# Four cross-attention layers on eight cores: output products next to the scores, a new order of the last steps, and keys, values and queries copied by ScalarE alone

## The chip, the cores and the metric

The kernel runs as one launch on the 8 cores of one Trainium2 chip. Each core takes 2 of the 16 batch elements and works alone; nothing is exchanged. The metric is the device time of the slowest core, in microseconds, the median of several runs.

## What is computed

x is (16, 256, 256) and ctx is (16, 77, 512), all fp32. Four attention layers follow each other, each on the output of the one before:

```
layer 0:   q = rmsnorm(x) @ wq      16 heads of 16; k, v = ctx @ wk, wv with 4 shared heads
           x = x + softmax(q k^T / 4) v @ wo
layer 1-3: q = x @ Wq; k, v = ctx @ Wk, Wv      16 heads of 64
           logits = q k^T / 8 + col_bias        (-20 (1 - mask) on four token columns)
           x = x + softmax(logits) v @ Wo + bo
```

## The kernel before

Everything of a core (512 tokens, 154 keys) stays in SBUF. x is held transposed, channels on partitions. In layers 1 to 3 the values are first multiplied with Wo, head by head; that product is called u, so that the output is a sum over heads of probabilities times u, gathered straight into out_ps. To keep fp32 precision at a faster rate of TensorE, x, Wq, u and the transposed probabilities are split into a hi part (a cast by ScalarE) and a lo part (the difference, by VectorE, or by POOL for x and Wq), and each product is made of three.

The unit of work is a step: 128 tokens and 8 heads, so 8 steps a layer and 32 in all. A step k of a layer is batch element, half of the heads and token half (`where(k)`). Its parts are: `scores` (TensorE, line 514, two PSUM banks of four, by turns), `shift` (VectorE: maximum L820, subtraction L825), `exp` (ScalarE L730), `norm` (VectorE: sum L832, reciprocal L834; then POOL multiplies, L960 and L963), `turn` (TensorE transposes the probabilities of 4 pairs, L559) and, for every two steps, `rest` (L566, the last 13 keys of each head). Two steps form a group s; `attend(s, c)` (L607) is its output product for channel half c, 15 products of 256 columns. `result` (VectorE, L843) adds out_ps and the bias to x when both groups of a batch element are in.

Beside them run the jobs that make the operands: `k` and `v` (L458, 4 each a layer, two head pairs at a time), `q` (L471, two head pairs for one batch element), `u` (L487, two jobs, called swapped 0 and 1, for a batch element and half of the heads), `u_rest` (L501), and in layer 0 `q0`, `k0`, `v0`, `turn0`, `pv0` (head products) and `project0` (L620). All but the scores, attend and project0 write to `work`, three PSUM banks handed out by turns in the order of the jobs: job n takes bank n mod 3, and `begin` (L407) makes TensorE wait until job n - 3 is copied out. hi_done counts ScalarE's copies and lo_done VectorE's. A k, v or q job is copied in halves, first by ScalarE (L687, L690, L694, L710), then by VectorE (L789, L792, L796, L812), which waits for hi_done. A u, u_rest, turn or rest job is copied by ScalarE as its hi part (L698) and then subtracted by VectorE for its lo part (L802).

The order is written out by hand. `program_order` (L70) and `last_steps` (L159) give one list of steps, and every engine walks the whole list and does its own share of each entry in that order; an engine is a strict queue. `fill(l, k)` names the jobs placed in step k ahead of and behind its norm. In an even step of layers 1 to 3 the list is: turn and rest of earlier steps, scores, both output products of the group four steps back, exp, norm, u, and then the results, u_rest, the next turn. x of the next layer needs, behind the results, `x_parts`: x_hi on ScalarE (L734), then x_lo on POOL (L980); a q job waits for it. SP loads weights (a chunk of 1 MB of keys or values weights when the jobs of the chunk two back are done, Wq, Wo) and stores the four results.

`keys_named` and `keys_suppressed` (L886, L895) are small VectorE tables for the column bias of the next layer. They hang on scores 4 and 5 of each layer.

The tail (`last_steps`) is the rest of layer 3 from scores 5 on: its last u jobs stand behind scores 6 and 7, the last softmax is normalised by POOL, and both channel halves of the last sum are in out_ps, so both results wait for the last product (L837).

Of the kernel before, what the change touches and what calls it, by code (L numbers as in the profile page):

```python
# [28 lines left out]
P = 128  # L29
# [40 lines left out]
def program_order():  # L70
# [18 lines left out]
    def fill(l, k):  # L89

        if l == LAYERS:
            return [], []
        if l == 0:
            return [
                ([], some(0, "q0", 1) + some(0, "v0", 0)),
                ([], some(1, "k", 0)),
                ([], some(1, "k", 1)),
                ([], some(1, "k", 2) + some(1, "wq", 0)),
                ([], some(1, "k", 3) + some(1, "wq", 1)),
                ([], some(1, "v", 0)),  # L100
                ([], some(1, "v", 1)),
                (some(1, "v", 2), q(1, 0, 0, 1) + some(1, "v", 3)),
            ][k]
        if l == LAYERS - 1:
            return [
                ([], u(l - 1, 1, 1) + q(l, 0, 2, 3)),
                (some(l, "v", 1), some(l, "v", 2)),
                ([], u(l, 0, 0)),
                (some(l, "v", 3), q(l, 1, 0, 1) + some(l, "u_rest", 0)),
                ([], u(l, 0, 1)),  # L110
            ][k]
# [14 lines left out]
    for n in range(LAYERS * STEPS - 3):  # L126
# [12 lines left out]
        order += scores + turns + parts if l == 0 else turns + parts + scores  # L139
        parts = []  # L140
        attends = before >= 0 and before % QT == 0
        lb, s = before // STEPS, before % STEPS // QT
        if attends:
            shares = [(lb, "attend", (s, c)) for c in range(CT)] if lb else [(0, "pv0", s)]

            order += shares
# [12 lines left out]
def last_steps(l):  # L159


    def step(kind, *i):
        return [(l, kind, j) for j in i]

    def u(m):
        return [(l, "u", (1, m, swapped)) for swapped in range(2)]

    return (
        step("scores", 5) + step("q", (1, 2), (1, 3)) + step("turn", 3) + step("rest", 1) + step("exp", 5)
        + step("norm", 5)  # L170
        + step("scores", 6) + step("turn", 4) + step("attend", (1, 0)) + step("exp", 6) + step("norm", 6)
        + u(0) + step("u_rest", 1) + step("attend", (1, 1)) + step("result", 0)
        + step("scores", 7) + step("turn", 5) + step("rest", 2) + step("exp", 7) + step("norm", 7)
        + u(1) + step("attend", (2, 0)) + step("turn", 6, 7) + step("rest", 3) + step("attend", (2, 1))
        + step("attend", (3, 0), (3, 1)) + step("result", 1))
# [5 lines left out]
SCALAR_ALONE = ("v0", "turn0", "pv0")  # L181
SECOND = {step: n for n, step in enumerate(s for s in JOB if s[1] not in SCALAR_ALONE)}
BY_JOB = list(JOB)

# [6 lines left out]
def build(nc, keys_in, scaled_in, queries_in, values_in, wkv, wq, wo, masks, tokens, out_dram):  # L191
    with ExitStack() as ctx:
# [130 lines left out]
        attended = sem("attended")  # L323
        x_new = sem("x_new")
# [20 lines left out]

        def couple(l, kind, i):
            return bank((l, kind, i))[:, 0:2 * KEYS].rearrange("p (j b n) -> p j b n", j=2, b=CB)

# [57 lines left out]
        def _(pe):  # L406
# [69 lines left out]
            def u_jobs(l, b, m):  # L476

                out = [begin((l, "u", (b, m, swapped))) for swapped in range(2)]
                pe.wait_ge(lo_done, SECOND[l, "v", 2 * m + 1] + 1)
# [13 lines left out]
            def u_rest_job(l, b):  # L493
                out = begin((l, "u_rest", b))
                if b == 0:
                    pe.wait_ge(wo_in, 16 * l)
                    pe.wait_ge(lo_done, SECOND[l, "v", COUPLES - 1] + 1)
# [16 lines left out]
            def score(l, k):  # L514
# [8 lines left out]
                elif k % QT == 0:  # L523

                    pe.wait_ge(lo_done, max(SECOND[l, "q", (b, 2 * m + 1)], SECOND[l, "k", 2 * m + 1]) + 1)
# [26 lines left out]
            def turn(l, k):  # L552
                out = begin((l, "turn", k))
                n = l * STEPS + k
                pe.wait_ge(normed, n + 1)
# [6 lines left out]
            def rest(l, s):  # L562
                out = begin((l, "rest", s))
                for q in range(QT):
# [26 lines left out]
            def attend(l, s, c):  # L591

                b, m = s // 2, s % 2
                if c == 0:
# [3 lines left out]
                    if m == 0:  # L598

                        pe.wait_ge(x_new, l * CB + b)  # L600
                cs = slice(c * P, (c + 1) * P)
                for t in range(HT):
# [3 lines left out]
                    for i, (up, pp) in enumerate(((u_hi, pT_hi), (u_hi, pT_lo), (u_lo, pT_hi))):  # L606
                        last = nc.tensor.matmul(out_ps[:, c, :], up[:, b, m * HT + t, cs], pp[s % 2][:, t, :],  # L607
                                                start=(m == 0 and c == 0 and t == 0 and i == 0),
                                                stop=(m == 1 and c == CT - 1 and t == HT - 1 and i == 2))
# [51 lines left out]
        def _(act):  # L661
# [20 lines left out]
            def first_values(l, i):  # L682
# [4 lines left out]
                nc.scalar.copy(vt[:, 2 * i, :], bank((l, "v", i))[:, 0:KEYS])  # L687
                for t in range(2):
                    at = slot_of(0, t) * REST
                    last = nc.scalar.copy(vr[0:HD, 2 * i + t, :, at:at + REST], ps[0:HD, t, :, MAIN:SK])  # L690
                last.then_inc(hi_done, 1)

            def first_keys(l, i):
                nc.scalar.mul(kt[l % 2][:, 2 * i, :], bank((l, "k", i))[:, 0:KEYS], SCALE).then_inc(hi_done, 1)  # L694
# [5 lines left out]
            def first_half(l, kind, i):  # L700
# [5 lines left out]
                elif kind == "q0":  # L706
                    ins = nc.scalar.copy(q0_sb[:, i, 0:SQ], ps[:, 0:SQ])
                else:
                    b, i = i
                    ins = nc.scalar.copy(q_sb[:, 2 * i, tokens_of(b)], ps[:, 0:SQ])  # L710
# [41 lines left out]
            for l, kind, i in ORDER:  # L752
                if kind in JOBS:
                    act.wait_ge(filled, JOB[l, kind, i] + 1)
                    if kind == "k":
                        first_keys(l, i)
                    elif kind == "v":
                        first_values(l, i)
                    elif kind in ("k0", "q0", "q"):
# [17 lines left out]
        def _(dve):  # L777
# [6 lines left out]
            def second_values(l, i):  # L784

                if (l, i) == (1, 0):
                    dve.wait_ge(zeroed, 2)
                ps = couple(l, "v", i)
                nc.vector.tensor_copy(vt[:, 2 * i + 1, :], bank((l, "v", i))[:, KEYS:2 * KEYS])  # L789
                for t in range(2):  # L790
                    at = slot_of(1, t) * REST
                    last = nc.vector.tensor_copy(vr[HD:P, 2 * i + t, :, at:at + REST], ps[HD:P, t, :, MAIN:SK])  # L792
                last.then_inc(lo_done, 1)

            def second_keys(l, i):
                nc.vector.tensor_scalar(kt[l % 2][:, 2 * i + 1, :], bank((l, "k", i))[:, KEYS:2 * KEYS], SCALE, None,  # L796
                                        ALU.mult).then_inc(lo_done, 1)

# [5 lines left out]
            def second_half(l, kind, i):  # L804

                ps = bank((l, kind, i))[:, SQ:2 * SQ]
                if kind == "q0":
                    dst = q0_sb[:, i, SQ:2 * SQ]
                else:
                    b, i = i  # L810
                    dst = q_sb[:, 2 * i + 1, tokens_of(b)]
                nc.vector.tensor_copy(dst, ps).then_inc(lo_done, 1)  # L812
# [22 lines left out]

            def result(l, b):
                dve.wait_ge(attended, l * CB + b + 1)  # L837
                for c in range(CT):
                    xc = x[:, c, tokens_of(b)]
                    if l == 0:  # L840
                        last = nc.vector.tensor_tensor(xc, out_ps[:, c, :], xc, ALU.add)
                    else:
                        last = nc.vector.scalar_tensor_tensor(xc, out_ps[:, c, :], bo_sb[:, l - 1, c:c + 1], xc,  # L843
# [60 lines left out]
            for l, kind, i in ORDER:  # L904
# [5 lines left out]
                elif (l, kind, i) in SECOND:  # L910
# [3 lines left out]
                    if kind == "k":  # L914
                        second_keys(l, i)
                    elif kind == "v":
                        second_values(l, i)
                    elif kind in ("q0", "q"):
# [5 lines left out]
                elif kind == "scores":  # L924
# [7 lines left out]
                    elif l + 1 < LAYERS and i == 4:  # L932
                        keys_named(l + 1)
                    elif l + 1 < LAYERS and i == 5:
                        keys_suppressed(l + 1)
                elif kind == "norm":
                    totals(l, i)
                elif kind == "result":
# [3 lines left out]
        def _(pool):  # L942
            def normalise(l, k):

                n = l * STEPS + k
                pool.wait_ge(recips, n + 1)
# [4 lines left out]
                if l == 0:  # L951
# [4 lines left out]
                p = probs[n % 4]  # L956
                e = ex[n % 3][:].rearrange("p (s t n) -> p t s n", s=2, n=SK)
                r = recip[n % 3][:].rearrange("p (s t) -> p t s", s=2)
                main = p[:, 0:HP * P].rearrange("p (t s n) -> p t s n", s=2, n=MAIN)
                nc.gpsimd.tensor_tensor(main, e[:, :, :, 0:MAIN], r.unsqueeze(3).to_broadcast((P, HP, 2, MAIN)),  # L960
                                        ALU.mult)
                for s in range(2):
                    last = nc.gpsimd.tensor_tensor(  # L963
                        p[:, HP * P:PFLAT].rearrange("p (t n) -> p t n", n=SLOT)[:, :, s * REST:(s + 1) * REST],
                        e[:, :, s, MAIN:SK], r[:, :, s:s + 1].to_broadcast((P, HP, REST)), ALU.mult)
# [138 lines left out]
```

## Time and profile before

| | us |
|---|---|
| median of 3 runs (240.45 to 256.72) | 240.66 |
| the profiled execution | 239.22 |
| its span on the slowest core (core 2) | 237.5 |
| spans of the eight cores | 236.3 to 237.5 |
| TensorE busy | 222.6 (94%) |
| VectorE busy | 157.8 (66%) |
| ScalarE busy | 96.5 (41%) |
| POOL busy | 75.2 (32%) |

The span runs from the first to the last instruction of a core; the time of an execution holds a little more. PE is TensorE, PEld its weight loads, DVE VectorE, ACT ScalarE, POOL GpSimd, SP SyncE. L12 is line 12 of the kernel before. The times in a chain are counted from the start of the span. A wait for several semaphores is put down to the one that came last.

### The profile page before, as it was taken

Reading aid. Unit: us, or ns where it says so; the run is one execution under the profiler, and the core shown is the slowest. Engines: PE = TensorE matmul, PEld = TensorE weight load, DVE = VectorE, ACT = ScalarE, POOL = GpSimd, SP = SyncE. Lnnn points to the kernel's source line nnn. Section 1 sums busy time; section 2 is a strip of 40 time slices with the busy share of each in tenths; the row PEclk is TensorE's granted clock in tenths of the full one; section 3 lists DMA queues with packets and bytes.
Section 4 is the critical chain, followed back from the end, with each engine's and each line's share of the span. In section 5 each row is a group of like instructions: output and inputs, shape, how many; then the busy total and the mean of one; then the engine's idle time right before and its main releaser. Section 6 shows DMA issues by size and latency. Waiting matters only on the chain.

```text
span 237.5 us, 6110 instructions; the slowest of 8 cores (236.3 to 237.5 us)
## 1 busy us (share of the span) xinstructions
PE 222.6 (94%) x2592; PEld 192.2 (81%) x2592; DVE 157.8 (66%) x310; ACT 96.5 (41%) x212; POOL 75.2 (32%) x124
## 2 busy tenths in 40 slices
PE   7899997999799999899999999999999989999794
PEld 6577785798479889699899688996998979886594
DVE  0379898545676657885475766677655869569951
ACT  2424864335533336432442532446224334336340
POOL 6342563321234024821202332353402222122220
PEclk9999999999979999999999999999999999999999
DMA  6990446507300400013247600050314000000101
GB/s 167 271 335 36 179 127 229 179 0 217 141 3 0 179 3 0 3 29 150 58 149 262 244 3 0 3 179 0 110 70 161 18 3 3 1 3 3 44 0 47
DMA packets 3819, 21.44 MB, mean 90 GB/s; under 512 B 452, under 2 KB 976, under 8 KB 1488
## 3 DMA queue, kind: packets, MB, share of 16 engines
q1 hardware_dynamic: 3744, 21.03, 26.5%
q8 instruction: 21, 0.34, 0.6%
q14 instruction: 6, 0.05, 0.1%
q10 hardware_dynamic: 48, 0.01, 0.0%
HBM read 20.52 MB, written 0.52 MB: 89 GB/s over the span
## 4 chain that ended last, share of the span: by engine, by line
PE 68%; DVE 20%; ACT 4%; DMA 3%; issue 2%; POOL 1%; SPq 0%; DVEq 0%; ACTq 0%
PE work L458 17%; PE out_ps L607 17%; PE work L471 15%; PE work L487 4%; PE scores L546 4%; DVE ex L825 3%; DVE top L820 3%; DVE total L832 3%; DVE u_lo L802 3%; DMA x<-queries_in 3%; PE work L559 2%; PE out_ps L620 2%; DVE pT_lo L802 2%; PE scores L541 2%; DVE x L843 2%
## 5 line engine op out<-in xcount | busy, mean ns | idle before, releaser
L960 POOL TENSOR_TENSOR probs<-ex,recip 128x512 f32<-128x512 f32 x24 | 25.5, 1062 | 106.2 <-DVE recip L834 106.2
L458 PE MATMUL work<-k_words,wkv_sb 128*128 128x154 f32 x384 | 55.0, 297 | 0.9 <-DVE u_lo L802 0.5
L458 PEld LDWEIGHTS work<-k_words,wkv_sb 128*128 128x128 f32 x384 | 51.1, 189 | 3.6 <-DVE u_lo L802 0.9
L607 PE MATMUL out_ps<-pT_hi,u_hi 128*128 128x256 f32 x120 | 35.2, 293 | 0.0
L607 PE MATMUL out_ps<-pT_lo,u_hi 128*128 128x256 f32 x120 | 33.9, 282 | 0.0
L607 PE MATMUL out_ps<-pT_hi,u_lo 128*128 128x256 f32 x120 | 33.8, 282 | 0.0
L832 DVE TENSOR_REDUCE total<-ex 128x8 f32<-128x616 f32 x32 | 25.4, 794 | 12.1 <-ACT ex L730 9.2
L730 ACT ACTIVATE ex<-ex 128x616 f32<-128x616 f32 x24 | 17.2, 718 | 29.8 <-DVE ex L825 29.8
L471 PE MATMUL work<-x_hi,wq_hi 128*128 128x256 f32 x96 | 28.5, 296 | 0.6 <-ACT vr L690 0.6
L825 DVE TENSOR_TENSOR ex<-scores,top 128x616 f32<-128x616 f32 x32 | 25.6, 800 | 3.1
L802 DVE TENSOR_TENSOR u_lo<-work,u_hi 128x512 fp32r<-128x512 f32 x30 | 19.3, 679 | 12.3 <-ACT u_hi L698 12.3
L471 PE MATMUL work<-x_lo,wq_hi 128*128 128x256 f32 x96 | 27.1, 282 | 0.0
L471 PE MATMUL work<-x_hi,wq_lo 128*128 128x256 f32 x96 | 27.1, 282 | 0.0
L820 DVE TENSOR_REDUCE top<-scores 128x8 f32<-128x616 f32 x32 | 25.3, 791 | 2.2 <-PE scores L546 1.5
L802 DVE TENSOR_TENSOR pT_lo<-work,pT_hi 128x512 fp32r<-128x512 f32 (+1 forms) x36 | 20.4, 597 | 6.2 <-ACT pT_hi L698 6.1
L607 PEld LDWEIGHTS out_ps<-pT_hi,u_hi 128*128 128x128 f32 x120 | 22.9, 191 | 1.6 <-issue 0.8
L698 ACT CAST u_hi<-work 128x512 fp32r<-128x512 f32 x30 | 16.2, 587 | 16.9 <-PE work L487 16.2
L607 PEld LDWEIGHTS out_ps<-pT_lo,u_hi 128*128 128x128 f32 x120 | 22.9, 191 | 0.0
L607 PEld LDWEIGHTS out_ps<-pT_hi,u_lo 128*128 128x128 f32 x120 | 22.9, 191 | 0.0
L698 ACT CAST pT_hi<-work 128x512 fp32r<-128x512 f32 (+1 forms) x36 | 17.4, 518 | 8.7 <-PE work L559 8.1
L471 PEld LDWEIGHTS work<-x_hi,wq_hi 128*128 128x128 f32 x96 | 18.2, 190 | 3.0 <-issue 2.0
L812 DVE COPY q_sb<-work 128x256 f32<-128x256 f32 x26 | 10.8, 415 | 13.8 <-ACT q_sb L710 12.6
(101 smaller groups left out, 341.6 us busy)
## 6 DMA issues: line engine op xcount, KB each, us to landing
wkv_sb<-wkv SPq DMA_DIRECT2D x12, 1024.0 KB, 6.2
wq_sb<-wq SPq DMA_DIRECT2D x3, 1024.0 KB, 10.6
wo_sb<-wo SPq DMA_DIRECT2D x3, 1024.0 KB, 6.1
x<-queries_in SPq DMA_DIRECT2D x1, 512.0 KB, 6.5
out<-x SPq DMA_DIRECT2D x4, 128.0 KB, 1.8
k_words<-keys_in SPq DMA_DIRECT2D x1, 436.0 KB, 4.6
v_words<-values_in SPq DMA_DIRECT2D x1, 387.0 KB, 8.0
scaled_words<-scaled_in SPq DMA_DIRECT2D x1, 257.0 KB, 5.3
```

The source lines that it names most:

```text
L458: last = nc.tensor.matmul(out[:, j * KEYS:(j + 1) * KEYS], wkv_sb[n % 2][:, e, at:at + P], ctx_sb[:, e, :], start=(e == 0), stop=(e == ET ...
L471: last = nc.tensor.matmul(out[:, t * SQ:(t + 1) * SQ], wp[:, c, j * P:(j + 1) * P], xp[:, c, tokens_of(b)], start=(c == 0 and n == 0), sto ...
L487: last = nc.tensor.matmul(out[swapped][at:at + MAIN, i * C:(i + 1) * C], vt[rows, j, b * SK:b * SK + MAIN], wo_sb[rows, j, :], start=True, ...
L607: last = nc.tensor.matmul(out_ps[:, c, :], up[:, b, m * HT + t, cs], pp[s % 2][:, t, :], start=(m == 0 and c == 0 and t == 0 and i == 0), ...
L698: nc.scalar.copy(dst, src).then_inc(hi_done, 1)
L730: nc.scalar.activation(e, e, ACT.Exp).then_inc(exped, 1)
L802: nc.vector.tensor_tensor(dst, src, hi.bitcast(F32), ALU.subtract).then_inc(lo_done, 1)
L812: nc.vector.tensor_copy(dst, ps).then_inc(lo_done, 1)
L820: nc.vector.tensor_reduce(t, s, AX.X, ALU.max).then_inc(maxed, 1)
L825: nc.vector.tensor_tensor(ex[n % 3][:].rearrange("p (a h n) -> p a h n", a=2, n=SK), s, t.unsqueeze(3).to_broadcast((P, 2, HH // 2, SK)), ...
L832: nc.vector.tensor_reduce(total[n % 2][:], heads(ex[n % 3][:]), AX.X, ALU.add).then_inc(totalled, 1)
L960: nc.gpsimd.tensor_tensor(main, e[:, :, :, 0:MAIN], r.unsqueeze(3).to_broadcast((P, HP, 2, MAIN)), ALU.mult)
```

## The change

The list of steps is changed in this way. In even steps of layers 1 to 3 the two u jobs that stood behind norm now stand between scores and the output products. In step 4 of a layer the first output product stands ahead of the scores and the second behind the u jobs. u_rest changes places with the results behind it. In layer 3 the u jobs of the second batch element are moved forward (to step 4 and behind scores 6), the softmax of step 5 stands ahead of turn 3, the second product of group 1 moves behind scores 7, and turn 6 ahead of products (2,0).

```
+        if l == 0:
+            order += scores + turns + parts + shares
+        elif k == QT * CB:
+            order += turns + parts + shares[:1] + scores + between + shares[1:]
+        else:
+            order += turns + parts + scores + between + shares
```

```
     return (
+        step("scores", 5) + step("q", (1, 2), (1, 3)) + step("exp", 5) + step("norm", 5) + step("turn", 3)
+        + step("rest", 1) + step("u_rest", 1)
         + step("scores", 6) + step("turn", 4) + step("attend", (1, 0)) + step("exp", 6) + step("norm", 6)
+        + step("u", (1, 1, 0), (1, 1, 1))
         + step("scores", 7) + step("turn", 5) + step("rest", 2) + step("exp", 7) + step("norm", 7)
+        + step("attend", (1, 1)) + step("result", 0) + step("turn", 6) + step("attend", (2, 0))
+        + step("turn", 7) + step("rest", 3) + step("attend", (2, 1), (3, 0), (3, 1)) + step("result", 1))
```

Here `shares` are the output products and `between` the u jobs taken out of what stood behind norm. In step 4 of layer 3 `u(l, 1, 0)` is added to the fill behind `u(l, 0, 1)`.

Keys, values and queries of layers 1 to 3 are copied whole by ScalarE, and TensorE's waits for them are on hi_done:

```
-SCALAR_ALONE = ("v0", "turn0", "pv0")
+SCALAR_ALONE = ("v0", "turn0", "pv0", "k", "v", "q")
...
+                nc.scalar.copy(vt[:, 2 * i:2 * i + 2, :].rearrange("p j n -> p (j n)"),
+                               bank((l, "v", i))[:, 0:2 * KEYS])
+                for s in range(2):
+                    rows = slice(s * HD, (s + 1) * HD)
+                    for t in range(2):
+                        at = slot_of(s, t) * REST
+                        last = nc.scalar.copy(vr[rows, 2 * i + t, :, at:at + REST], ps[rows, t, :, MAIN:SK])
...
+                nc.scalar.mul(kt[l % 2][:, 2 * i:2 * i + 2, :].rearrange("p j n -> p (j n)"),
+                              bank((l, "k", i))[:, 0:2 * KEYS], SCALE).then_inc(hi_done, 1)
...
+                nc.scalar.copy(q_sb[:, 2 * i:2 * i + 2, tokens_of(b)], pair_of(bank((l, "q", (b, i))))
+                               ).then_inc(hi_done, 1)
```

In the tail VectorE normalises the last step (`normalise_last`, semaphore normed_last) in place of POOL; the sums of the last batch element go to two of the scores banks instead of out_ps, each channel half with a start and a stop of its own, and the result of half 0 waits for its own half (half_attended):

```
+            return scores[:, c, 0:SQ] if (l, b) == LAST else out_ps[:, c, :]
...
+                nc.vector.tensor_tensor(*main, ALU.mult).then_inc(normed_last, 1)
+                for s in range(2):
+                    nc.vector.tensor_tensor(*tails[s], ALU.mult).then_inc(normed_last, 1)
...
+                    if c == 0 and (l, b) == LAST:
+                        dve.wait_ge(half_attended, 1)
```

The penalty tables are made in other steps:

```
-                    elif l + 1 < LAYERS and i == 4:
+                    elif l + 1 < LAYERS and i == (5 if l == 0 else 1):
                         keys_named(l + 1)
-                    elif l + 1 < LAYERS and i == 5:
+                    elif l + 1 < LAYERS and i == (6 if l == 0 else 2):
                         keys_suppressed(l + 1)
```

## Rows read from the trace of the kernel before

**Rows 1.** The page: busy time by engine; the chain that ended last, by engine.

```profile
PE 222.6 (94%) x2592; PEld 192.2 (81%) x2592; DVE 157.8 (66%) x310; ACT 96.5 (41%) x212; POOL 75.2 (32%) x124
...
PE 68%; DVE 20%; ACT 4%; DMA 3%; issue 2%; POOL 1%; SPq 0%; DVEq 0%; ACTq 0%
```

**Rows 2.** Chain in order of time, around scores 2 of layer 2: start, us, what.

```profile
126.78 0.26 PE scores L541 x4
127.03 0.53 PE scores L546 x32
127.56 3.78 PE out_ps L607 x30
131.34 1.03 PE work L487 x16
...
134.31 0.78 DVE x L843 x2
135.09 0.61 DVE u_lo L802
135.74 2.37 PE work L458 x16
```

**Rows 3.** Waits: engine, line waited; for whom; us in total, times, longest.

```profile
DVE q_sb L812 <- ACT q_sb L710: 12.6, 14, 1.2
...
PEld work L487 <- DVE pT_lo L802: 3.8, 2, 1.9
...
PEld scores L541 <- DVE q_sb L812: 1.9, 3, 0.7
...
PEld work L587 <- DVE vr L792: 1.4, 1, 1.4
...
PEld work L458 <- DVE kt L796: 0.9, 2, 0.5
```

**Rows 4.** Span and mean granted clock of two of the eight cores.

```profile
core 2: 237.5 us, clock 0.991
...
core 5: 237.4 us, clock 0.999
```

**Rows 5.** Groups of instructions, shapes apart: count, busy us, mean ns, idle before.

```profile
L825 DVE TENSOR_TENSOR ex<-scores,top 128x616 f32<-128x616 f32 x32 | 25.6, 800 | 3.1
L960 POOL TENSOR_TENSOR probs<-ex,recip 128x512 f32<-128x512 f32 x24 | 25.5, 1062 | 106.2 <-DVE recip L834 106.2
...
L698 ACT CAST u_hi<-work 128x512 fp32r<-128x512 f32 x30 | 16.2, 587 | 16.9 <-PE work L487 16.2 <-PE work L501 0.7
...
L812 DVE COPY q_sb<-work 128x256 f32<-128x256 f32 x26 | 10.8, 415 | 13.8 <-ACT q_sb L710 12.6 <-ACT q_sb L707 0.6
...
L710 ACT COPY q_sb<-work 128x256 f32<-128x256 f32 x24 | 9.0, 373 | 20.8 <-PE work L471 20.7
...
L980 POOL TENSOR_TENSOR x_lo<-x,x_hi 128x512 fp32r<-128x512 f32 x6 | 7.6, 1272 | 13.4 <-ACT x_hi L734 13.4
...
L687 ACT COPY vt<-work 128x154 f32<-128x154 f32 x12 | 3.5, 288 | 17.3 <-PE work L458 17.3
...
L690 ACT COPY vr<-work 64x26 f32<-64x26 f32 x24 | 3.0, 178 | 0.0
```

**Rows 6.** Chain in order of time: the two projections of layer 0.

```profile
41.87 1.73 PE out_ps L620 x8
...
64.77 0.61 DVE pT_lo L802
65.47 1.35 PE work L487 x16
66.82 3.31 PE out_ps L620 x8
```

**Rows 7.** Chain in order of time: scores 2 of layer 3, first last result.

```profile
188.68 0.26 PE scores L541 x4
...
234.36 0.48 DVE x L843
```

More of the change, by code:

```diff
@@ L137, in program_order @@
         scores = [(l, "scores", k)]
-        order += scores + turns + parts if l == 0 else turns + parts + scores
-        parts = []
         attends = before >= 0 and before % QT == 0
         lb, s = before // STEPS, before % STEPS // QT
+        shares, between = [], []
         if attends:
             shares = [(lb, "attend", (s, c)) for c in range(CT)] if lb else [(0, "pv0", s)]
-            order += shares
+            between = [job for job in after_norm if job[1] == "u"][:2]
+            after_norm = [job for job in after_norm if job not in between]
+        if l == 0:
[4 more added lines that the diff above has]
+            order += turns + parts + scores + between + shares
+        parts = []
         order += before_norm + [(l, "exp", k), (l, "norm", k)]
@@ L344, in on_blocks, with sums, shares_of @@
                     row_is_half[:].unsqueeze(2).to_broadcast((P, HB, SK)))
+        def sums(l, b, c):
+            return scores[:, c, 0:SQ] if (l, b) == LAST else out_ps[:, c, :]
         def couple(l, kind, i):
             return bank((l, kind, i))[:, 0:2 * KEYS].rearrange("p (j b n) -> p j b n", j=2, b=CB)
+        def shares_of(n):
+            p = probs[n % 4]
+            e = ex[n % 3][:].rearrange("p (s t n) -> p t s n", s=2, n=SK)
+            r = recip[n % 3][:].rearrange("p (s t) -> p t s", s=2)
+            main = p[:, 0:HP * P].rearrange("p (t s n) -> p t s n", s=2, n=MAIN)
+            tails = p[:, HP * P:PFLAT].rearrange("p (t n) -> p t n", n=SLOT)
+            return ((main, e[:, :, :, 0:MAIN], r.unsqueeze(3).to_broadcast((P, HP, 2, MAIN))),
+                    [(tails[:, :, s * REST:(s + 1) * REST], e[:, :, s, MAIN:SK],
+                      r[:, :, s:s + 1].to_broadcast((P, HP, REST))) for s in range(2)])
         def slot_of(s, t):
@@ L686, in first_values, with keys, queries @@
                 ps = couple(l, "v", i)
[L687 to L690, printed above, removed]
-                last.then_inc(hi_done, 1)
-            def first_keys(l, i):
-                nc.scalar.mul(kt[l % 2][:, 2 * i, :], bank((l, "k", i))[:, 0:KEYS], SCALE).then_inc(hi_done, 1)
+                nc.scalar.copy(vt[:, 2 * i:2 * i + 2, :].rearrange("p j n -> p (j n)"),
[5 more added lines that the diff above has]
+                        last = nc.scalar.copy(vr[rows, 2 * i + t, :, at:at + REST], ps[rows, t, :, MAIN:SK])
+                last.then_inc(hi_done, 1)
+            def keys(l, i):
+                nc.scalar.mul(kt[l % 2][:, 2 * i:2 * i + 2, :].rearrange("p j n -> p (j n)"),
+                              bank((l, "k", i))[:, 0:2 * KEYS], SCALE).then_inc(hi_done, 1)
+            def queries(l, b, i):
+                nc.scalar.copy(q_sb[:, 2 * i:2 * i + 2, tokens_of(b)], pair_of(bank((l, "q", (b, i))))
+                               ).then_inc(hi_done, 1)
             def hi_part(l, kind, i):
@@ L755, in _ @@
                     if kind == "k":
-                        first_keys(l, i)
+                        keys(l, i)
                     elif kind == "v":
-                        first_values(l, i)
-                    elif kind in ("k0", "q0", "q"):
+                        values(l, i)
+                    elif kind == "q":
+                        queries(l, *i)
+                    elif kind in ("k0", "q0"):
                         first_half(l, kind, i)
```

96 lines of the change are left out of this document (41 added, 55 removed).

## The prediction

> **What bounds the kernel now.** I read the busy shares and the chain that ended last, then the chain in order of time, the waits and the cores. TensorE is busy 222.6 of 237.5 us and carries 68% of the chain; VectorE has 20%, ScalarE 4% [rows 1]. So the kernel is a list of products played nearly without a break, and only the breaks can be won. I laid the matmuls against the program's order: a step takes the same time wherever nothing holds it (scores 0.26 + 0.53 = 0.79, the output products of a group 3.78, u 1.03 [rows 2]), and all that steps take beyond that is some 18 us, 5.5 of them before layer 1. The waits view names the causes, and they are VectorE's: loading weights of u waits 3.8 us for it, scores 1.9 for a query half, a head product 1.4 for value tails, keys 0.9 for keys [rows 3]. Six of the eight cores repeat these breaks within 0.1 us. The other two show a clock of 0.991, as core 2 (237.5 us); core 5 takes 237.4 at 0.999 [rows 4], since its first loads land later. A time must hold for both kinds.
>
> The profiled execution took 239.22 us, 1.72 more than its span; the median of the runs is 240.66, 1.44 above it. I sum on the span and take the difference off the median.
>
> **Evictions by ScalarE alone.** Today a q pair is copied by two engines in turn (the second waits for hi_done): 0.373 on ScalarE, then 0.415 on VectorE [rows 5], which waits 12.6 us in 14 places for its turn [rows 3]. A copy of 512 columns is not in the trace; bounds are 0.5 and 0.75 (twice the half), the nearest row is the cast 128x512 out of PSUM, 0.587 [rows 5], and I take 0.59. So 256 more columns cost 0.214, 0.84 ns each, and a copy of 308 columns 0.288 + 154 x 0.84 ns = 0.42. Values are 0.288 and two tails of 0.178 now [rows 5]; new they are 0.42 and four tails, between 0.7 (each tail starts 0.07 after the last, as the timeline has them) and 0.42 + 4 x 0.178 = 1.13. I take 0.7. ScalarE's 24 q, 12 k and 12 v jobs gain 24 x 0.21 + 12 x 0.13 + 12 x 0.25 = 9.7 us; VectorE loses 24 x 0.415 = 10 us of q and some 12 of keys and values. A bank is free 0.2 to 0.6 us sooner, and no longer waits behind VectorE's softmax.
>
> In layer 0 the second k job waits 0.45 and the first v job 0.29 for VectorE's keys (0.9 in rows 3), the second head product 1.4 for its value tails, as VectorE is busy with the penalty tables. ScalarE reaches these three banks before TensorE does. Gain 0.45 + 0.29 + 1.38 = 2.1; bounds 1.2 (the softmax chain takes some back) and 2.4. The tables (keys_named, keys_suppressed) move one step later in layer 0, and from steps 4 and 5 to 1 and 2 after it; TensorE waits for them in neither place but one, below. The wait for x_lo before the first q stays.
>
> A rule of the Trainium skill speaks against this part: TensorEngine Tiling (Array Packing), section PSUM Bottleneck, wants ScalarE and VectorE both used to empty PSUM. By it the work that ScalarE gains would come onto the path.
>
> **u jobs between scores and output products.** Today an even step is scores, output products, u, u_rest, turn. u fills two of three banks, u_rest the third, and the turn needs u's bank back, which takes both halves of u. Counted from scores 2 of layer 2 (126.78), u ends at 5.6, the results at 8.3, u_rest's lo half at 8.9, and the k job that needs its bank starts at 8.96 [rows 2]; the q behind it at 11.1. With u in front: scores to 0.79, u 1.8, products 5.6, u_rest 6.6, turn 7.0, rest 7.3, scores 8.1, k 10.3; u's lo halves are done at 4.3. But this q needs x_lo. u_rest's lo half now stands ahead of the results on VectorE and ends at 8.0, the results take 0.87, to 8.8, x_hi about 0.63, x_lo 1.27 [rows 5] with its start, to 10.8. So q starts at 10.85 with a new wait of 0.5, against 11.15. Gain 0.3, not 0.8; the same at step 6 of layer 2, and 0.55 at step 6 of layer 1. Sum 1.15; bounds 0 (the results 0.4 later still) and 2.5 (without the new wait).
>
> Products (0,0) ahead of scores 4 cover the copies of the q pair before them, so the stall of 0.65 for the second query half goes in layers 1 and 2 (most of the 1.9 in rows 3). Gain 1.3; bounds 1.0 and 1.3.
>
> Step 2 of layer 1 gets worse. u's second bank is freed by u_rest's lo half, at 64.77 [rows 6]; today a head product (1.0) stands in that gap and u starts at 65.47. Now u is ahead, starts at about 65.1 (the tables moved to step 1 delay VectorE by 0.3), and behind it come the head product and a wait of 0.5 for its copy, which the projection needs. Against the six cores the next k job comes 0.5 later. Loss 0.5; bounds -0.2 and 1.2.
>
> Moved steps and queues: u and the products issue no DMA. On SP the load of wo waits for the last u and comes earlier; the chunk loads wait for k and v jobs, whose order stays, and land 6 us and more before use. POOL loses one normalisation, and nothing is moved past its others.
>
> **Last layer and tail.** From scores 2 of layer 3 to the last product it takes 45.7 us [rows 7]. The steps in the new order at their unheld times give 42.5. What is late next: turn 4 waits 0.55 for the lo half of turn 3, whose hi half is behind exp 5 on ScalarE; rest 2 waits 0.3 for the bank of u (1,1); products (2,0) 0.15 for turn 5's lo half. The wait of 1.9 before u (1,1) (the longest of the 3.8 in rows 3) goes. The last normalisation, on VectorE, takes about 0.7 (the subtraction over 616 columns is 0.80) against 1.06 on POOL [rows 5]; bounds 0.5 and 1.1. Its softmax, four passes of 0.7 to 0.8, ends as products (2,0) do and is covered by them and by products (1,1), 1.9 each; without them the tail would be 1 us longer. Gain 45.7 - 42.5 - 1.0 = 2.2; bounds 1 and 3.2. At the end the first result no longer waits for the last 15 products, so of two sums of 0.48, 0.40 apart, one leaves the path. Gain 0.4.
>
> **Sum.** 2.1 + 1.15 + 1.3 - 0.5 + 2.2 + 0.4 = 6.65 off a core without a clock fall. On core 2 the clock fell to half (1.2 of 2.4 GHz) after TensorE's 1.55 us without work in step 2, and the projection took 3.31 instead of 1.73 us [rows 6]; it lost 0.95 there against the six. The gap at this place grows to 2.2, so more cores may fall, and I take half of that, 0.45, for the slowest. Net 6.2: 240.66 - 6.2 = 234.5 us, span 231.3. The Trainium skill (TensorE: Matmul & The Clock Gate, Why this matters for your kernels) warns of gaps between bursts of matmuls, and the row agrees with it.
>
> **Rivals.** *Given back*: what the reordering wins turns into other waits (results late for x_lo, lo halves late for turns), and the slowest core falls. For it: VectorE is last on most of TensorE's waits [rows 3] and its softmax keeps its length; against: it loses 22 us of work. Left are layer 0 (2.1), the query stall (1.3) and the end (0.4), less 0.5 and 0.95: 2.35, so 238.3.
>
> *No new waits*: x_lo comes in time (0.5 at three places), the tail is unheld (1.0), the head product costs nothing (0.5), no core falls (0.45): 3.45 more, 231.0. For it: the relief of VectorE; against: the steps behind the results don't shorten.
>
> *Slower*: ScalarE, one queue with exponents and hi halves, becomes what frees the banks. In ten places u now follows the scores, and its banks must be free 1.3 us after the job ahead of the turn; my slack there is 0.6. Beyond it the new work is on the path: 9.7 us, 244.2. For it: only three banks, and the skill's rule above; against: ScalarE is busy 41%.
>
> **How the numbers follow.** Forecast 0.62 (own range 232.5 to 236.5), given back 0.18, no new waits 0.14, slower 0.06. A measurement of this kernel tells about 2% from no change, 4.8 us: faster is below 235.8. Of the forecast 0.08 lies above that, so faster is 0.54 + 0.14 + 0.01 of the rest = 0.69; slower by over 2% (245.5) is half of the last case, 0.03; within 0.28. The range leaves out half of the best case and the slower one: 231.5 to 238.5.
>
> **What would show it.** Right: no wait of TensorE on VectorE for q, k or v; q pairs in 0.59 and values in 0.7; scores 4 of layers 1 and 2 without idle; some 0.5 of waiting for x_lo at the q behind the results; 2.2 us without matmuls at the first u of layer 1; 43.5 us from scores 2 of layer 3 to the last product. Wrong: TensorE waiting for ScalarE's value copies at u, the second head product of layer 0 still late, or turn 7 waiting for the last normalisation.

## The result, and the profile after

The changed kernel ran at 234.12, 234.48, 250.99 and 254.73 us and in one further execution at 233.36, the kernel before at 240.45, 240.66, 256.72 and 257.35. In some executions of either kernel two or more cores are granted a clock of 0.81 for some 160 us (so in the profile of the first experiment), so the plain medians of the four, 248.69 before and 242.74 after (the latter outside the forecast's range of 231.5 to 238.5), mix two kinds, and everything below compares undisturbed executions, or the cores of a profile that were spared. The ratio of the undisturbed ones is 0.9727 (95% interval 0.967 to 0.9784): faster, by some 6.6 us, from 240.6 to 234.0 in the mean. The profiled execution took 234.12 us.

The page: busy time by engine; then the chain that ended last, by engine. These lines answer to [rows 1].

```profile
PE 222.4 (96%) x2592; PEld 192.7 (83%) x2592; DVE 135.3 (58%) x241; ACT 107.7 (46%) x236; POOL 73.6 (32%) x121
...
PE 67%; DVE 15%; issue 5%; ACT 5%; POOL 5%; DMA 2%; DVEq 0%; POOLq 0%
```

VectorE lost 22 us of work and ScalarE gained 11, but TensorE's busy time is the same. Span and mean granted clock of three cores, answering to [rows 4]:

```profile
core 0: 230.8 us, clock 0.985
...
core 3: 232.4 us, clock 0.985
...
core 5: 232.1 us, clock 0.978
```

Before, six cores stood at about 1 and two at 0.991. Now seven stand at 0.985 and core 5 at 0.978. Not every execution is like that: of the 40 cores of five undisturbed executions of this kernel (these three and two of the first experiment) 29 show such a fall, and 11 kept a clock of 1.0, with spans of 227.3 to 228.8 us; those at 0.985 took 230.2 to 232.4, those at 0.978 took 232.1 to 233.4, and the slowest core was always one that fell. To see where time came from, I laid the starts of matmuls against the program's order. On core 0, whose clock didn't fall in the kernel before, in us:

| stretch | before | after | gain | forecast |
|---|---|---|---|---|
| start of the span to the first query job | 8.22 | 8.75 | -0.53 | 0 |
| to scores 2 of layer 1 (layer 0) | 53.77 | 51.52 | 2.25 | 2.1 |
| to scores 3 of layer 1 | 7.64 | 11.18 | -3.54 | -0.5 and -0.45 |
| to scores 2 of layer 3 | 117.88 | 113.85 | 4.03 | 2.45 |
| to the end of the last product | 45.71 | 42.83 | 2.88 | 2.2 |
| to the end of the span | 3.4 | 2.7 | 0.7 | 0.4 |
| sum | 236.6 | 230.8 | 5.8 | 6.2 |

The first line is the arrival of the first loads, which varies from core to core (8.4 to 10.3 us in the profile after; 10.28 on core 3, which is why it is the slowest). Layer 0 and the last layer repeat on all cores within 0.15; the two stretches between differ where the clock stayed low for longer (core 5: 12.35 and 114.17) or fell later, so that a part of the loss comes behind the border (core 7: 10.91 and 114.10). The third stretch is where time was lost. There the chain in order of time reads so, on core 3 (start, us, what); behind it stand the first q job of layer 2, and the end of the kernel:

```profile
60.44 0.81 DVE top L838
...
61.34 0.81 DVE ex L843
...
62.18 0.72 ACT ex L766
62.89 0.47 ACT u_hi L737
63.37 0.50 ACT pT_hi L737
...
64.90 1.63 PE work L508 x16
66.53 1.91 PE work L613 x16
...
68.46 0.38 ACT o L711
...
68.88 3.59 PE out_ps L651 x8
...
103.42 1.27 POOL x_lo L1004
...
104.83 3.10 PE work L492 x24
...
222.67 0.69 DVE probs L859
...
223.51 0.63 PE work L583 x4
...
224.35 5.40 PE scores L635 x45
229.77 0.48 DVE x L873
```

The projection of 8 instructions (`project0` of the second batch element) took 3.59 us, that of the first one, in the kernel before, 1.73 [rows 6]. The windows of the same core show the clock behind it (window, length, busy us and instructions of each engine, granted clock, DMA share, GB/s):

```profile
60.00:65.30 5.30, 3.14 (x88) 2.14 (x81) 4.62 (x9) 1.96 (x4) 0.98 (x1) 1.00 0.19 73
65.30:72.00 6.70, 6.21 (x38) 3.47 (x31) 4.27 (x8) 2.06 (x4) 1.96 (x6) 0.50 0.01 2
72.00:75.00 3.00, 3.00 (x53) 2.64 (x51) 2.19 (x5) 1.38 (x3) 0.71 (x2) 0.98 0.00 0
```

TensorE stood for 2.3 us (2.16 counted by its matmuls), and then the granted clock was 0.50, the lower level of 1.2 GHz, for 6.8 us. The waits view (engine, line, for whom; total, times, longest) has that pause as its largest single wait:

```profile
PEld work L508 <- issue: 2.3, 1, 2.3
...
PE work L492 <- POOL x_lo L1004: 1.8, 4, 0.6
...
PEld work L583 <- DVE pT_lo L825: 0.5, 1, 0.5
```

Of [rows 3], the waits for q_sb, vr and kt on VectorE are gone. Three q jobs now wait for x_lo, 0.41 each without a matmul; laid by starts they come 0.68 later, as the key or value job ahead of them takes 2.78 instead of 2.10. (The fourth of the 1.8, before layer 1, is 0.57, and the kernel before has 0.57 at that place too.) The groups with shapes apart:

```profile
L732 ACT COPY q_sb<-work 128x512 f32<-128x512 f32 x24 | 14.1, 587 | 23.6 <-PE work L492 23.5
...
L724 ACT COPY vr<-work 64x26 f32<-64x26 f32 x48 | 6.1, 178 | 0.1
L728 ACT ACTIVATE kt<-work 128x308 f32<-128x308 f32 x12 | 5.1, 424 | 10.9 <-PE work L479 10.8
L718 ACT COPY vt<-work 128x308 f32<-128x308 f32 x12 | 5.0, 416 | 15.7 <-PE work L479 15.7
...
L859 DVE TENSOR_TENSOR probs<-ex,recip 128x512 f32<-128x512 f32 x1 | 0.7, 691 | 0.0
```

### The profile page after: what moved, and what is told of

It is laid out like the page before. It is cut to its first block, busy times and chain, and to the rows that moved or that the text cites. A ratio compares the mean times of both kernels' runs of the same rounds, so it can differ in the third digit from the quotient of the medians.

```text
span 232.4 us, 6062 instructions; the slowest of 8 cores (230.5 to 232.4 us)
## 1 busy us (share of the span) xinstructions
PE 222.4 (96%) x2592; PEld 192.7 (83%) x2592; DVE 135.3 (58%) x241; ACT 107.7 (46%) x236; POOL 73.6 (32%) x121
## 4 chain that ended last, share of the span: by engine, by line
PE 67%; DVE 15%; issue 5%; ACT 5%; POOL 5%; DMA 2%; DVEq 0%; POOLq 0%
PE work L479 16%; PE work L492 15%; PE out_ps L635 10%; PE work L508 3%; PE scores L567 3%; DVE top L838 3%; DVE ex L843 3%; DVE total L850 3%; PE work L583 2%; DVE u_lo L825 2%; PE scores L635 2%; POOL x_lo L1004 2%; DMA k_words<-keys_in 2%; DVE pT_lo L825 2%; PE work L602 2%
## 5 line engine op out<-in xcount | busy, mean ns | idle before, releaser
L987 POOL TENSOR_TENSOR probs<-ex,recip 128x512 f32<-128x512 f32 x23 | 24.4, 1060 | 107.2 <-DVE recip L852 100.4
L635 PE MATMUL out_ps<-pT_hi,u_hi 128*128 128x256 f32 x100 | 29.6, 296 | 0.0
L492 PE MATMUL work<-x_hi,wq_hi 128*128 128x256 f32 x96 | 27.8, 290 | 1.8 <-POOL x_lo L1004 1.8
L635 PE MATMUL out_ps<-pT_lo,u_hi 128*128 128x256 f32 x100 | 28.2, 282 | 0.0
L635 PE MATMUL out_ps<-pT_hi,u_lo 128*128 128x256 f32 x100 | 28.2, 282 | 0.0
L732 ACT COPY q_sb<-work 128x512 f32<-128x512 f32 x24 | 14.1, 587 | 23.6 <-PE work L492 23.5
L635 PEld LDWEIGHTS out_ps<-pT_hi,u_hi 128*128 128x128 f32 x100 | 19.0, 190 | 3.5 <-issue 3.5
L635 PEld LDWEIGHTS out_ps<-pT_lo,u_hi 128*128 128x128 f32 x100 | 19.1, 191 | 0.0
L635 PEld LDWEIGHTS out_ps<-pT_hi,u_lo 128*128 128x128 f32 x100 | 19.1, 191 | 0.0
```

The source lines that it names most:

```text
L492: last = nc.tensor.matmul(out[:, t * SQ:(t + 1) * SQ], wp[:, c, j * P:(j + 1) * P], xp[:, c, tokens_of(b)], start=(c == 0 and n == 0), sto ...
L635: last = nc.tensor.matmul(sums(l, b, c), up[:, b, m * HT + t, cs], pp[s % 2][:, t, :], start=(m == 0 and t == 0 and i == 0 and (c == 0 or ...
L732: nc.scalar.copy(q_sb[:, 2 * i:2 * i + 2, tokens_of(b)], pair_of(bank((l, "q", (b, i))))).then_inc(hi_done, 1)
L987: nc.gpsimd.tensor_tensor(*main, ALU.mult)
```

## The experiments

Two things asked for a cause: the 11.18 of the third stretch, and 2.3 us more gain behind it than forecast. My theory of the first was that the pause of TensorE ahead of u costs twice, once as idle time and once as clock, and the second is larger. Its rival was that the new copies on ScalarE, or the tables at their new place, slow this stretch. My theory of the second was fewer handovers between products of different tile shapes (how many rows and columns of the array a product uses, 128*128 or 64*64 in a timeline) or number formats. Its rival was relief of VectorE.

**The changed kernel again**, nothing edited.

> The changed kernel again, on the chip of the other three, as their yardstick. Ratio to before 0.973 (0.967 to 0.979). My theory of the clock fall (TensorE stands still 2.3 us in step 2 of layer 1, and the clock is at half right after it) expects the fall there again on most cores; the rival (the falls of the first profile were chance, as on 2 of 8 cores before) expects it on two or three cores, at any place.

Ratio 0.9777 (0.9711 to 0.9843). On cores 0, 1, 4 and 5 of its profile the clock fell to half again, at 62.8 to 64.7, for 6.8 or 10.2 us, and the stretch took 10.89 to 12.36. The fall belongs to the kernel, though not to every core of every execution. The interval of this repetition reaches within 2% of no change, so alone it would leave the gain unclear.

**The head product ahead of u**, in step 2 of layer 1 (the job in the pause before).

```
+    for step, ahead_of in (((0, "pv0", 3), (1, "u", (0, 0, 0))),):
+        order.remove(step)
+        order.insert(order.index(ahead_of), step)
```

> Only the head product of step 2 of layer 1 goes back in front of the u jobs. Theory: the gap there shrinks from 2.3 to 1.3 to 1.5 us, the projection no longer waits for its head product's copy, few cores fall, and from scores 2 to the first key job of layer 2 it takes 8.5 to 9 us instead of 12: ratio to before about 0.96, 3 us less than the changed kernel. Rival (chance): the same falls as the changed kernel, and only 0.5 us less.

Its times gave no ratio. The lowest, 234.3, is no better than the changed kernel's: its core 7 took 232.6 us at a clock of 0.978. On cores 2 to 5 of its profile the pause is 1.76 instead of 2.16, and the stretch took 7.22 where the clock stayed up (core 4) and 8.77 to 8.91 where it fell, for 3.4 us (cores 2, 3, 5), against 11.18. So where the clock falls, the place of this product is worth 2.3 us, since the clock is low for 3.4 instead of 6.8 us; where it stays up, 1.0 (8.19 without a fall, worked out below, against 7.22). It doesn't keep the clock up. Cores 4 and 2 of this profile also price a fall of 3.4 us: 1.69 (8.91 against 7.22).

**A keys job in the pause**, by the same loop, which moves one entry:

```
+        ((2, "k", 0), (1, "u_rest", 0)),
```

> The first key job of layer 2 is moved two steps ahead, to stand between scores 1 and u_rest of layer 1, so that TensorE has 2.1 us of products while VectorE and ScalarE finish the softmax in front of u_rest's halves; nothing else. Theory: the gap of 2.3 us falls under 0.5, no core falls at this place, and the span is 5 us under the changed kernel's: ratio 0.950 to 0.955. Rival (the fall has nothing to do with the gap): 2 us less, ratio 0.965, with the clock still falling.

Ratio 0.9507 (0.9467 to 0.9547), median 228.73 us. The clock is 1.0 on all eight cores, and at least 0.999 on all of them in three more executions (228.01 to 228.55 us). TensorE's timeline of core 0, the step in question first, then step 2 of layer 2 (start, us, engine, line, operation, tile, shapes, count, idle before):

```profile
63.69 0.70 PE L573 MATMUL scores<-kt,q_sb 64*64 64x77 f32 x32
64.50 1.09 PE L514 MATMUL work<-wo_sb,vt 64*64 64x256 f32 x16
65.52 1.07 PE L619 MATMUL work<-pT,v_pad 77*32 77x256 f32 x16
67.08 1.99 PE L657 MATMUL out_ps<-o,v_words 128*128 128x256 f32 x8 [0.49 <-ACT o L717]
...
121.75 0.70 PE L573 MATMUL scores<-kt,q_sb 64*64 64x77 f32 x32
122.28 1.03 PE L514 MATMUL work<-wo_sb,vt 64*64 64x256 f32 x16
123.25 0.39 PE L641 MATMUL out_ps<-pT_hi,u_hi 128*128 128x256 f32 x1
...
127.03 1.07 PE L528 MATMUL work<-wo_sb,vr 128*32 128x256 f32 x16
```

The same four lines of the changed kernel, core 0:

```profile
60.43 0.70 PE L567 MATMUL scores<-kt,q_sb 64*64 64x77 f32 x32
63.30 1.67 PE L508 MATMUL work<-wo_sb,vt 64*64 64x256 f32 x16 [2.16 <-issue]
64.89 1.93 PE L613 MATMUL work<-pT,v_pad 77*32 77x256 f32 x16
67.32 3.55 PE L651 MATMUL out_ps<-o,v_words 128*128 128x256 f32 x8 [0.49 <-ACT o L711]
```

u starts 0.81 behind the scores line instead of 2.87, which is 2.06 less, and the product takes 1.99 instead of 3.55. From the first query job to the last product core 0 takes 214.54 instead of 219.38, 4.84 less. The keys job costs 2.30 here and saves 2.10 where it was; so 2.06 - 0.20 = 1.86 of the 4.84 is the pause, and the rest, 2.98, the clock. Theory and size hold: the next run gives 3.04 for the clock in another way.

**The tables back at steps 4 and 5**, in the changed kernel.

```
-                    elif l + 1 < LAYERS and i == (5 if l == 0 else 1):
+                    elif l + 1 < LAYERS and i == 4:
...
-                    elif l + 1 < LAYERS and i == (6 if l == 0 else 2):
+                    elif l + 1 < LAYERS and i == 5:
```

> The changed kernel with the penalty tables at scores 4 and 5 of each layer, as before. Theory: u_rest's lo half of layer 1 comes 0.3 us sooner, and the gap in front of the first u is 2.0 us instead of 2.3; in layer 0 VectorE is held by POOL as before, but no bank waits for it, so layer 0 takes 51.5 us from the first query job to scores 2 of layer 1, as in the changed kernel. Rival (the move is what gives layer 0 its gain): layer 0 takes 53.8 us as before, or near it.

The pause shrinks by 0.29, to 1.88, and layer 0 stays at 51.52: the 0.3 of delay by the tables is right. Its times gave no ratio, but its profile has the cleanest price of the clock: cores 6 and 2 have the same pause, and of the two the clock fell on core 2 alone (of the others that were spared, it fell on core 3 and not on core 7). TensorE's timeline, core 6 first:

```profile
62.98 1.09 PE L508 MATMUL work<-wo_sb,vt 64*64 64x256 f32 x16 [1.88 <-ACT pT_hi L737]
64.00 1.07 PE L613 MATMUL work<-pT,v_pad 77*32 77x256 f32 x16
65.56 1.99 PE L651 MATMUL out_ps<-o,v_words 128*128 128x256 f32 x8 [0.49 <-ACT o L711]
67.39 0.60 PE L583 MATMUL work<-ident,probs 128*128 128x128 f32 x4
...
63.78 1.09 PE L508 MATMUL work<-wo_sb,vt 64*64 64x256 f32 x16 [1.88 <-ACT pT_hi L737]
64.81 1.82 PE L613 MATMUL work<-pT,v_pad 77*32 77x256 f32 x16
67.10 3.78 PE L651 MATMUL out_ps<-o,v_words 128*128 128x256 f32 x8 [0.47 <-ACT o L711]
70.67 1.06 PE L583 MATMUL work<-ident,probs 128*128 128x128 f32 x4
```

From u to the turn core 6 takes 4.41 and core 2 6.89; over the stretch 7.90 against 10.94. The fall alone costs 3.0 us. With the pause of the changed kernel, 0.29 longer, the stretch without a fall would take 7.90 + 0.29 = 8.19.

**The kernel before with ScalarE's copies alone**: keys, values, queries as in the change, all else as before.

> The kernel before with only the evictions of keys, values and queries changed to ScalarE alone; order, tail and tables as before. Theory (the sum of the prediction): layer 0 gains 2.1, the two waits for the second query half shrink from 0.65 to some 0.35, the tail gains 0.3, so 3 us and ratio 0.987. Rival (ScalarE becomes what frees the banks): 0 or a loss, ratio 1.0 to 1.02, with TensorE waiting on ScalarE's copies.

Ratio 0.9882 (0.9834 to 0.993), median 237.69 us; that is under 2%, so by the measure used here the time counts as the same, but the stretches tell more. Layer 0 takes 51.52, so the whole gain of 2.25 there is the copies'. The stretch from scores 3 of layer 1 to scores 2 of layer 3 gives 0.29, where I had expected 0.6, and the last layer nothing (45.76), where I had expected 0.3. The third stretch is 7.64 or, on the three cores of eight whose clock fell behind the pause of 1.47, 8.58, as before: the copies don't touch it. So the copies alone give neither the middle's 4.0 nor the tail's 2.9; these came with the new order (and 0.9 of the tail with the last normalisation, below). The new order without the copies was never run, so it is not shown that the order would give as much if VectorE still had its old work.

**A product moved ahead of the scores** in six even steps, on the kernel with the keys job moved. This adds two changes of number format a step and none of tile shape.

```
-        elif k == QT * CB:
+        elif k == QT * CB or len(shares) == 2:
```

> The kernel of e2_key_between, and in six even steps of layers 1 to 3 the first output product goes in front of the scores, as step 4 has it. It holds nothing up, but makes TensorE change twice more a step between products of fp32r and of fp32. Theory (each change costs about 0.1 us, which is where 1.6 us of the gain that the prediction didn't have come from): 6 x 2 x 0.1 = 1.2 us more, 1.0 of it from scores 3 of layer 1 to scores 2 of layer 3 (112.75 us after 111.75). Rival (a change costs nothing): 111.75.

One run. The moved product now stands ahead of scores 2 of layer 3, where one stretch ends, so the two must be taken together: on its cores 2 to 5 the middle and the end take 113.46 + 41.58 = 155.04, against 111.75 + 42.84 = 154.59. Laid step by step, 0.57 of this is a new wait for x_lo before a q of layer 3 (the v job ahead of it 2.67 instead of 2.10), and everything else sums to -0.11. Changing the number format costs nothing that shows.

**A product between scores and u** in the same six steps. This adds two changes of tile shape a step.

```
-            order += turns + parts + scores + between + shares
+            order += turns + parts + scores + shares[:len(shares) - 1] + between + shares[len(shares) - 1:]
```

> The kernel of e2_key_between, with the first output product of six even steps of layers 1 to 3 between the scores and the u jobs instead of behind these. e5 added two changes a step between fp32r and fp32 and cost nothing, so the number format isn't what saves 0.25 us a step. New theory, the shape: scores and u are tiles of 64 rows and 64 columns, all else 128 columns wide; going from a full tile to a small one or back costs about 0.1 us over going on in the same size, e5 kept that number (turn, product, scores) and this one adds two changes a step: 6 x 0.2 = 1.2 us more, 154.6 us from scores 3 of layer 1 to the last product becoming 155.8. Rival (what counts is something else, as what was loaded last): 154.6 to 154.9.

One run, 230.55 us: 113.49 + 43.53 = 157.02, 2.43 more than 154.59. TensorE's timeline of core 0 at step 2 of layer 2, to be laid beside the lower half of the one above:

```profile
121.53 0.70 PE L573 MATMUL scores<-kt,q_sb 64*64 64x77 f32 x32
122.17 0.39 PE L641 MATMUL out_ps<-pT_hi,u_hi 128*128 128x256 f32 x1
...
124.14 1.09 PE L514 MATMUL work<-wo_sb,vt 64*64 64x256 f32 x16
125.17 0.39 PE L641 MATMUL out_ps<-pT_hi,u_hi 128*128 128x256 f32 x1
...
127.16 1.07 PE L528 MATMUL work<-wo_sb,vr 128*32 128x256 f32 x16
```

From its row of scores to u_rest it is 5.63 instead of 5.28 (121.75 to 127.03 above): 0.35 for two changes more, with not a wait between. Six steps give 2.1, and 0.39 is again a new wait for x_lo. So a change of tile shape costs 0.17 us, where I had put 0.1, and no view shows it as a wait. (u_rest is a third shape, 128*32 in the rows above, which the expectation counts with the full ones.)

In the changed kernel the same thing is seen with fewer changes. TensorE's rows of step 0 of layer 2, core 0: scores and the turn behind the q pair, first in the kernel before, then in the changed one. Between them stand the same jobs, 30 products, u and the q pair, and no wait:

```profile
108.70 0.70 PE L546 MATMUL scores<-kt,q_sb 64*64 64x77 f32 x32
...
117.15 0.60 PE L559 MATMUL work<-ident,probs 128*128 128x128 f32 x4
...
108.96 0.70 PE L567 MATMUL scores<-kt,q_sb 64*64 64x77 f32 x32
...
117.02 0.60 PE L583 MATMUL work<-ident,probs 128*128 128x128 f32 x4
```

They take 8.45 and 8.06. Before, u stood between full products, now it stands next to the scores, which are of its shape: two changes fewer, 0.19 each.

**The last softmax normalised by POOL again**, on the kernel with the keys job moved.

```
-                    if (l, i) == (LAYERS - 1, STEPS - 1):
-                        normalise_last()
...
-                if n == LAYERS * STEPS - 1:
-                    return
```

> The kernel of e2_key_between, with the last softmax normalised by POOL in the old way (semaphore normed) in place of VectorE; the rest of the tail as changed. Theory (VectorE's 0.7 ends just as products (2,0) do, and POOL needs 1.06 + 0.5 and signals once): turn 7 waits 0.7 to 0.9 us and the stretch from scores 2 of layer 3 to the last product is 43.6 us instead of 42.84. Rival (the products hide either): 42.84.

One run, 229.18 us; the last stretch takes 43.72 instead of 42.84. VectorE's normalisation is worth 0.9, so the chain through the last softmax still sets the end here.

**Turns ahead of q**, to fill the three new waits for x_lo, beside the keys job.

```
+        ((2, "k", 0), (1, "u_rest", 0)),
+        ((1, "turn", 6), (2, "q", (0, 0))),
+        ((2, "turn", 2), (2, "q", (1, 0))),
+        ((2, "turn", 6), (3, "q", (0, 0))),
```

> The kernel of e2_key_between, and in the three places where a q job waits 0.58 us for x_lo, the turn that stood behind the q pair (0.44) goes in front of it. Theory: the turn fills the wait, which falls to some 0.15, so 1.3 us less than e2_key_between: from scores 3 of layer 1 to scores 2 of layer 3 110.5 us instead of 111.75, ratio to before 0.945. Rival (x_lo comes later by as much, since the turn's copies take ScalarE and VectorE): no change, 0.951.

Its times gave no ratio; cores 0 to 5 of its profile have spans of 224.2 to 225.4 us, against 224.9 to 227.0 with the keys job alone. It ran once more:

> The kernel of e7_both again, for an interval: 1.3 us under e2_key_between's 228.6 us, ratio to before 0.945 (0.940 to 0.950).

Ratio 0.9465 (0.9387 to 0.9543), median 227.32 us. The stretch that holds the three places takes 110.46 instead of 111.75: 0.43 a place, so the waits were real.

**The best version found**: with these four, one more value job of layer 1 stands ahead of its first q, and in the tail turn 3 and rest 1 stand ahead of exp 5.

```
+        ((1, "v", 3), (1, "q", (0, 0))),
...
+        step("scores", 5) + step("q", (1, 2), (1, 3)) + step("turn", 3) + step("rest", 1) + step("exp", 5)
+        + step("norm", 5) + step("u_rest", 1)
```

> The kernel of e7_both with two more waits filled: in layer 0 the last value job goes in front of the q pair that waits 0.73 us for x_lo, and in the tail turn 3 and rest 1 go in front of exp 5 again, so that turn 4 doesn't wait 0.55 us for turn 3's lo half. Theory: 0.7 less in layer 0 and 0.3 to 0.5 less in the tail, span 1.1 us under e7_both, ratio to before about 0.941. Rival (the softmax of step 5 comes late then and turn 5 or rest 2 waits instead): 0.7 less only.

Ratio 0.9392 (0.9321 to 0.9462), lowest time 225.68 us. Layer 0 gives 0.8 where 0.7 was expected (53.02 instead of 53.82), the tail only 0.13 for 0.3 to 0.5: with turn 4's wait gone, the chain that ended last runs through VectorE's work of steps 6 and 7 to turn 7.

## Why the prediction was right, and where it was not

The time, 234.5 us, came out in the undisturbed executions (233.36, 234.12 and 234.48), but not step by step: two terms missed, by 2.6 one way and 2.3 the other on core 0, and cancelled. That the total fits is luck.

- *Layer 0*, 2.1: right, 2.25, and the copies alone give it.
- *Copies*: q pairs took 0.587 for 0.59, keys 0.424 and the values' main part 0.416 for 0.42, tails 0.178. A whole value job took 0.83 for 0.7, so ScalarE gained 11.2 us of work for 9.7; nothing waited for it. No product waits for VectorE's keys, values or queries. By the rule I set against it (the Trainium skill, TensorEngine Tiling (Array Packing), section PSUM Bottleneck) this should have cost time; the run with the copies alone differs from that: it was 1.2% quicker, with ScalarE busy 45% of the span.
- *Step 2 of layer 1 and the clock*, -0.5 and -0.45: **the first step that failed** is the clock's term, "I take half of that, 0.45". The pause came as forecast (2.16 of idle time for 2.2), and without a fall the stretch would have taken 8.19 for the 8.14 of the forecast (7.64 + 0.5). But the clock fell on all eight cores of the profile instead of two, for 6.8 us or more instead of 3.4, and the price was 3.0. The forecast had weighed by a half the 0.95 that the fall cost in the kernel before. Two things were wrong in that. First, 0.95 wasn't the whole price even there: products lost 1.6 us on core 2, and 0.64 of it vanished in a wait, the turn behind the projection taking 0.44 us up to the next job instead of 1.08. In the new order no wait stands there to take anything up. Second, a longer pause brought a longer fall. Where no wait takes it up, a fall cost about half of the time that it lasted: 1.69 for 3.4 us, 3.04 for 6.8, and 4.6 for 10.2 (core 5, 221.0 from its first query job to the last product, against 216.4 without a fall). What stands behind the pause is what pays: the head product and the projection, 2.9 us of products on core 6 of the run with the tables back, take 5.4 on core 2 (the starts above, less the wait of 0.5).
- *The middle*, 1.15 + 1.3 = 2.45: measured 4.03, and *the last layer*, 2.2: measured 2.88. The mechanisms were right: the stall at scores 4 is gone, the new waits for x_lo put three q jobs back by 0.68 for 0.5, the weight loads of turn 4 wait 0.54 for 0.55 and of rest 2 0.42 for 0.3, and the last normalisation took 0.69. Turn 7 did wait for it, which had been named as a sign of being wrong, but for no more than 0.2 us (the products ahead of it took 2.09 instead of 1.89). **The second step that failed** is the assumption under both sums, "a step takes the same time wherever nothing holds it". A job's time depends on the shape of the one behind it. Before, in such a step, the 64x64 scores were followed by full products, these by 64x64 u and that by the full q or by u_rest; now it is scores, u, products and then q or u_rest. Scores fell from 0.79 to 0.69, u from 1.02 to 0.96, the products ahead of a q pair from 3.78 to 3.69 and the pair from 3.01 to 2.87: 0.38 in a step with q, two changes of shape fewer. With u_rest, a third shape, it is one change fewer and 0.15 (5.44 to 5.29). Over the nine such steps these differences sum to some 2.5, 2.1 in the middle and 0.4 in the last layer. Less 3 x 0.18 for the longer waits for x_lo, that is 1.9 of the 2.26 missing (1.58 and 0.68); the rest, 0.3 in the last layer, is not traced. The Trainium skill, TensorEngine Tiling (Array Packing), section Key Properties, states that changing the tiling mode drains TensorE. The trace agrees in that a change costs time, 0.15 to 0.19 us here; read against the new order the rule points at this term.
- *The end*, 0.4: about right, 0.5 on most cores (3.16 to 2.66) and 0.7 on core 0.
- *Rivals*: *Given back* was wrong: nothing else than the waits for x_lo came in return. That ScalarE becomes what frees the banks was wrong too; no matmul waits more than 0.5 us for one of its copies. *No new waits* was half right: the cores whose clock stayed up took at most 228.8 us, which with the 1.8 outside the span would be about 230.6 for its 231.0, but by the handovers, not by the waits.

What stays open is why the clock fell on 29 of 40 cores and not on the others, and why it was low for 6.8 us on most of them and for 10.2 on some. The length of the pause was varied only together with the order of the jobs around it, so how the fall depends on the length alone is not shown.

## What to carry to other kernels

Where TensorE's list is nearly full, count the places where the tile shape changes from job to job, and put jobs of one shape side by side: here that took no more work, and its gain showed in no view of waits. A pause of 2 us in such a list is not priced by its own length (here 1.9 us of idle time brought 3 us of lower clock); move a job of which nothing is waited for (here a keys job) into it before anything else. When a forecast hits, lay the stretches side by side all the same; here the total hid two errors of 2.3 and 2.6 us, and finding them led to a kernel 3.4% faster still (0.9392 against 0.9727).

## What the hardware showed

Changes between full 128x128 and 64x64 tiles cost TensorE 0.17 to 0.19 us each without any idle time in the views (5.63 against 5.28 us over the same jobs with two more, 8.06 against 8.45 with two fewer), and changes of number format nothing (-0.11 us over six steps). The pause of 1.47 us in the kernel before was followed by a granted clock of 0.5 for 3.4 us on two cores of eight (three with the copies alone), the one of 2.16 us in the changed kernel by 6.8 us or more on all eight of the profile, and with the keys job in its place no core fell. As far as these runs show, it is chance which core has such a fall: the undisturbed executions of the kernel before had from none to four cores of eight with one, those of the changed kernel from four to eight. Between the two lengths, 1.76 us gave 3.4 us on three of cores 2 to 5, and 1.88 us gave 6.8 us on cores 2 and 3 and nothing on 6 and 7. One core of the best version also had its clock at half for 6.8 us from 11.0 us on, at the very start, and its layer 0 took 56.15 instead of 53.02.
